# A graph network kernel in eight stages: where attention weights are merged, how blocks end, when a count table is stored, how scores are spread

## The chip, the cores and the metric

One core of a Trainium2 chip runs the whole program. The metric is the device time of one execution in microseconds; the times shown are medians of several executions. The engines are TensorE (PE, with its weight loads as PEld), VectorE (DVE), ScalarE (ACT), GpSimd (POOL) and SyncE (SP), which issues most DMAs. GpSimd issues the indirect DMAs, whose rows are picked by an index table.

## The reference, cut to what matters

The input is 625 nodes of 768 numbers and 20000 directed edges with three types. Eight layers follow one another, each as `x = x + layer(layernorm(x))`. Those that the change touches:

```python
# L0 gnn: GATv2, 8 heads, then 1 head
e = leaky_relu(fs[src] + fd[dst], 0.2)
logits = einsum('ehd,hd->eh', e, attn)
alpha = segment softmax of logits over dst
out = segment_sum(alpha * fs[src], dst)
# L1 gnn: GAT, 8 heads of 128, then 1 head of 768
h = x @ W.T;  e = leaky_relu(a_src[src] + a_dst[dst], 0.2), with a = h . att
# L2 gnn: RGAT, 3 relations, 4 heads, then 1 head
xr = einsum('nd,rdf->rnf', x, W)
alpha = leaky_relu((xr @ q)[type, dst] + (xr @ k)[type, src], 0.2)
# L2 ffn: 32 small experts, whose last two matrices W3 and Wl are multiplied together ahead of time
```

## The kernel before

Nodes are padded to 640 and lie as five row tiles of 128. Edges lie as 160 columns of 128. Since many edges share a node pair, the kernel works on dense 640x640 tables: how often each (dst, src) pair occurs (one table for all edges and one for each type), and for GATv2 the score of each pair.

**Edge stages.** `edge_scores` runs twice, once for each GATv2 layer. GpSimd goes through the 160 edge columns (a step each): it gathers the source rows and the target rows (L690) and, five steps later, scatters the finished scores into the table (L699), after the previous scatter into the same table has landed. VectorE adds the two rows (L725), weighs and reduces them (L735 to L749). Beside this the stage counts pairs: VectorE and ScalarE make one-hot tiles (L731, L796, L799), TensorE multiplies them into PSUM (L822 to L825). The first edge stage has two count passes of 80 steps (C = 2), the second one pass (C = 1). After a pass VectorE copies the counts out of PSUM (`save_counts`) and SyncE stores them.

**Merged score vectors.** Attention scores of a projection are the input times (W times the attention vector). `Merger` makes these products early: SyncE loads a turned weight matrix in six to eight chunks into one buffer (L399), each chunk only after the one before it has landed, and TensorE multiplies 128-column pieces with the vectors (L412). A matrix is an item. `score_vectors` says which matrices belong to which edge stage: two (L0 layer 2) to the first, eight (L1 layers 1 and 2, L2 layers 1 and 2 with three relations each) to the second. `pieces` deals the products over the count passes, in between the one-hot products, with three empty pieces after each item. In the second edge stage half of the pieces lie in the only pass; TensorE does the other half after it. Then follows a loop over the 32 experts of the L2 ffn (L863): SyncE loads W3 and Wl, TensorE multiplies them, ScalarE copies (L813), SyncE stores. In SyncE's list all the item loads stand first, then the two count stores, then a wait for both, then the expert loads. `empty_bank` on VectorE takes the merged vectors out of PSUM, in the second stage ahead of its last two turns of eight steps.

**Attention.** `attend` reads table rows tile by tile, adds the logarithms of the counts, takes the softmax and multiplies with the values. For GAT and RGAT the score of a pair is a sum of a column and a row; `spread` copies each row of scores onto all 128 partitions: TensorE turns the scores, multiplies them with a picking matrix in fp32 (L1520), a slice of 640 numbers at a time, and ScalarE copies each slice out of PSUM (L1532). The four calls have 8, 1, 12 and 3 slices.

Of the kernel before, what the change touches and what calls it, by code (L numbers as in the profile page):

```python
# [5 lines left out]
ALU = mybir.AluOpType  # L6
ACT = mybir.ActivationFunctionType
F32 = mybir.dt.float32
# [6 lines left out]
P = 128  # L15
# [92 lines left out]
def setup(nc, m, g, one):  # L108
# [25 lines left out]
    with ExitStack() as ctx:  # L134
# [11 lines left out]
        with nc.Block() as block:  # L146
# [102 lines left out]
def normalise(nc, m, src, dst, eps, scale=None, shift=None, turned=None, ahead=None, onto=None):  # L249

    with ExitStack() as ctx:
# [7 lines left out]
        with nc.Block() as block:  # L259
# [93 lines left out]
def score_vectors(g, stage):  # L353

    flat = lambda a: a.rearrange("h c -> (h c)")
    if stage == "edges_1":
        return [ScoreVectors("L0_2", [g["L0_gnn_Wos_turned"], g["L0_gnn_Wod_turned"]], [flat(g["L0_gnn_attno"])], factor=0.2)]
    made = [ScoreVectors(f"L1_{k}", [g[f"L1_gnn_W{k}"]], [flat(g[f"L1_gnn_att_src{k}"]), flat(g[f"L1_gnn_att_dst{k}"])], own=(k == 1))
            for k in (1, 2)]
    return made + [ScoreVectors(f"L2_{k}", [g[f"L2_gnn_W{k}_turned"][r] for r in range(3)], [g[f"L2_gnn_k{k}"], g[f"L2_gnn_q{k}"]])  # L360
                   for k in (1, 2)]

class Merger:
# [4 lines left out]
    def __init__(self, nc, m, sb, groups):  # L369
# [9 lines left out]
        self.pieces = [piece for n, (v, _) in enumerate(self.items) for piece in [(n, k) for k in range(v.kk)] + [None] * 3]  # L379
        self.pieces = [None] * 4 + self.pieces  # L380

# [3 lines left out]
    def load(self, sp):  # L385
# [6 lines left out]
        for n, (v, k) in enumerate(self.items):  # L392
            if n:
                sp.wait_ge(self.ready.sem, self.ready.at(n))
            for c in range(v.chunks):
# [3 lines left out]
                sp.dma_start(self.view(v)[:, c], v.turned[k][c * v.r:(c + 1) * v.r]).then_inc(self.turned_in.sem, 16)  # L399
                self.chunks_loaded += 1  # L400
# [40 lines left out]
class Projection:  # L441
# [44 lines left out]
    def run(self, columns, logs=None, clear=False):  # L486
# [20 lines left out]
        with nc.Block() as block:  # L507
# [119 lines left out]
def edge_scores(nc, m, g, coef, heads, grids, passes, saves, vectors, spare):  # L627
# [10 lines left out]
    with ExitStack() as ctx:  # L638
# [37 lines left out]
        LAG = 5  # L676

# [6 lines left out]
        with nc.Block() as block:  # L684
# [29 lines left out]
            def _(dve):  # L714
# [51 lines left out]
                if C == 2:  # L766
# [8 lines left out]
                    dve.wait_ge(counts_out.sem, counts_out.at(16))  # L775
                    save_counts(1, counts)
# [40 lines left out]
            def _(pe):  # L817
# [9 lines left out]
                for n_pass in range(C):  # L827
# [6 lines left out]
                    parts = min((ET // HOTS - 2) // 2, len(merger.pieces))  # L834
                    cuts = [1 + (ET // HOTS - 2) * k // parts for k in range(parts + 1)]
                    pieces = merger.pieces[n_pass * len(merger.pieces) // 2:(n_pass + 1) * len(merger.pieces) // 2]
# [31 lines left out]
            def _(sp):  # L868
# [4 lines left out]
                merger.load(sp)  # L873
                sp.wait_ge(emptied.sem, emptied.at(1))
                sp.dma_start(rows(saves[0]), counts[:]).then_inc(counts_out.sem, 16)
                if C == 2:
                    sp.wait_ge(log_made.sem, log_made.at(1))
                    sp.dma_start(m.logs[3].rearrange("(t p) s -> p t s", p=P), log[:]).then_inc(logs_out.sem, 16)
                    sp.wait_ge(emptied.sem, emptied.at(2))
                    sp.dma_start(rows(saves[1]), counts[:]).then_inc(counts_out.sem, 16)  # L880
                    sp.wait_ge(logs_out.sem, logs_out.at(16))
                else:
# [3 lines left out]
                    for e in range(experts + 1):  # L886
                        if e < experts:
# [12 lines left out]
                sp.wait_ge(counts_out.sem, counts_out.at(32))  # L900
# [6 lines left out]
        counts_out.close(32), merger.close()  # L907
# [12 lines left out]
def attend(nc, m, relations, heads, width, values, out, grids=None, broad=None, near=None, logs=()):  # L920
# [10 lines left out]
    with ExitStack() as ctx:  # L931
# [11 lines left out]
        with nc.Block() as block:  # L943
            @block.sync
            def _(sp):
                for t in range(T):
# [6 lines left out]
                    for k in range(G):  # L953
                        sp.dma_start(cells[k][:, t % 2], grids[k].rearrange("(d s) h -> d s h", s=NP)[rows]).then_inc(c.sem, 16)

# [161 lines left out]
        o_ready.close(U), o_saved.close(U)  # L1117
        if not G:
            s_ready.close(U), s_used.close(U)
            if R > 1:  # L1120
                a_ready.close(U)

def elu_rows(nc, m, rows, bias=None, plus=None, turned=None, ahead=None):

    e_ready, e_done, params, ready = (m.c[k] for k in ("elu_ready", "elu_done", "params", "rows_ready"))
    with ExitStack() as ctx:
# [3 lines left out]
        with nc.Block() as block:  # L1131
# [46 lines left out]
def gat_v2_block(nc, m, g):  # L1178

    with ExitStack() as ctx:  # L1180
# [11 lines left out]
        for layer, (heads, names) in enumerate(((8, ("W1s", "b1s", "W1d", "b1d", "attn1")), (1, ("Wos", "bos", "Wod", "bod", "attno")))):  # L1192
            attn = g["L0_gnn_" + names[4]]
            with ExitStack() as inner:
# [18 lines left out]
                attend(nc, m, 1, heads, D // heads, [fs], out, grids=grids, logs=(3,))  # L1213
# [16 lines left out]
def switch_block(nc, m, g):  # L1230
# [3 lines left out]
    with ExitStack() as ctx:  # L1234
# [11 lines left out]
        with ExitStack() as inner:  # L1246
# [5 lines left out]
            with nc.Block() as block:  # L1252
# [32 lines left out]
        with ExitStack() as inner:  # L1285
# [7 lines left out]
            with nc.Block() as block:  # L1293
# [49 lines left out]
def switch_experts(nc, m, N, chance, passed, send, fetch, wi, wo, E, F, CAP):  # L1343
# [10 lines left out]
    with ExitStack() as ctx:  # L1354
# [8 lines left out]
        with nc.Block() as block:  # L1363
# [132 lines left out]
def spread(nc, m, rows, n, broad):  # L1496

    total = rows.shape[2]
    t_ready, t_saved, o_ready, o_saved, ready = (m.c[k] for k in ("turned", "turned_saved", "mixed", "mixed_saved", "rows_ready"))
    with ExitStack() as ctx:  # L1500
        sb = scratch(nc, m, ctx)
        pick = sb("pick", [total, n, P], F32)
        turned = sb("turned_s", [total, NP], F32)
        with nc.Block() as block:  # L1504
            @block.vector
            def _(dve):
                nc.vector.tensor_copy(pick[:], m.ident[0:total, 0:n].unsqueeze(2).to_broadcast([total, n, P])).then_inc(ready.sem, 1)

            @block.tensor
            def _(pe):  # L1510
                for t in range(T):
                    ins = nc.tensor.transpose(m.psum[0:total, t // 4, (t % 4) * P:(t % 4 + 1) * P], rows[:, t], m.ident[:])
                ins.then_inc(t_ready.sem, 1)
                pe.wait_ge(ready.sem, ready.at(1))
                pe.wait_ge(t_saved.sem, t_saved.at(1))
                for j in range(n):
                    if j >= 2:
                        pe.wait_ge(o_saved.sem, o_saved.at(j - 1))
# [6 lines left out]
            def _(act):  # L1525
                act.wait_ge(t_ready.sem, t_ready.at(1))
                nc.scalar.activation(turned[:, 0:512], m.psum[0:total, 0, :], ACT.Copy)
# [1030 lines left out]
```

## Time and profile before

| | us |
|---|---|
| median of the runs | 4104.39 |
| lowest, highest of 3 runs | 4098.01, 4109.56 |
| the profiled execution | 4102.31 |
| its span (first to last instruction) | 4100.6 |
| TensorE busy | 3037.6 (74%) |
| VectorE busy | 1797.9 (44%) |
| ScalarE busy | 1242.1 (30%) |
| GpSimd busy | 1252.2 (31%) |
| mean granted TensorE clock | 0.873 of full speed |

The busy shares are averages over stages in which different engines work. Times in the views count from the span's start. The first edge stage lies at 142 to 859 us, the second at 1093 to 1812 us. Register, branch, semaphore, drain and DMA-issuing instructions are not counted as busy, and a drain has no row.

### The profile page before, as it was taken

How to read it: one execution, taken by the hardware profiler on the slowest of the kernel's cores; microseconds unless marked ns; L12 is line 12 of the kernel's file. 1: busy time of each engine (PE TensorE's matmuls, PEld its weight loads, DVE VectorE, ACT ScalarE, POOL GpSimd, SP SyncE). 2: the span in 40 equal slices, each digit the busy share in tenths (PEclk: the TensorE clock that was granted, in tenths of full speed). 3: DMA queues.
4: the chain of work that ended last, by engine and by line, in shares of the span. 5: the costliest groups of instructions: out<-in, count | busy, mean ns of one | idle time of the engine just before them, and what ended most of it. 6: DMA issues, size and time to landing. Idle time of an engine off the chain costs nothing. (4 is left out here: it accounts for less than half of the span.)

```text
span 4100.6 us, 41977 instructions
## 1 busy us (share of the span) xinstructions
PE 3037.6 (74%) x12498; PEld 1852.7 (45%) x12498; DVE 1797.9 (44%) x3629; ACT 1242.1 (30%) x1985; POOL 1252.2 (31%) x1118
## 2 busy tenths in 40 slices
PE   4777677756889734553687749789777889889995
PEld 2333233345444433123456425675455545546663
DVE  4588888857366654426357251561321011211111
ACT  0477677734278600111034010550211100000000
POOL 0477677710277777710024000420100000010001
PEclk9999999968989956876789869799888999889998
DMA  7666766642487779954421010111103200135622
GB/s 287 200 189 187 217 193 190 188 155 99 141 251 214 219 241 319 334 189 120 148 74 43 20 64 23 39 45 39 48 5 108 75 33 37 45 137 210 224 99 76
DMA packets 171238, 566.67 MB, mean 138 GB/s; under 512 B 44898, under 2 KB 54498, under 8 KB 167396
## 3 DMA queue, kind: packets, MB, share of 16 engines
q0 software_dynamic: 65840, 275.56, 22.5%
q1 hardware_dynamic: 105268, 289.41, 20.3%
q8 instruction: 77, 1.26, 0.1%
q14 instruction: 53, 0.43, 0.0%
HBM read 566.31 MB, written 69.34 MB: 155 GB/s over the span
## 5 line engine op out<-in xcount | busy, mean ns | idle before, releaser
L822 PE MATMUL psum<-from_hot,to_hot 128*128 128x512 bf16 x2400 | 620.6, 390 | 256.8 <-DVE from_hot L731 189.7
L546 PE MATMUL psum<-weights,HT 128*128 128x384 f32 (+7 forms) x1800 | 569.0, 478 | 29.7 <-DVEq L570 14.5
L690 POOL DMA_INDIRECT source_rows<-from_rows,from_row x320 | 354.2, 1107 | 482.4 <-POOLq L507 385.5
L725 DVE TENSOR_TENSOR summed<-source_rows,target_rows 128x776 f32<-128x776 f32 (+1 forms) x320 | 308.6, 965 | 387.3 <-DMA target_rows<-to_rows,to_row 384.4
L799 ACT ACTIVATE to_hot<-distance,ones 128x640 bf16<-128x640 f16 x480 | 397.4, 828 | 250.9 <-PE psum L825 240.6
L546 PEld LDWEIGHTS psum<-weights,HT 128*128 128x128 f32 x1800 | 338.0, 202 | 259.1 <-issue 72.0
L822 PEld LDWEIGHTS psum<-from_hot,to_hot 128*128 128x128 bf16 x2400 | 215.9, 100 | 527.2 <-issue 169.6
L796 ACT ACTIVATE distance<-iota,minus_to 128x640 f16<-128x640 f16 x480 | 390.0, 813 | 184.8 <-PEq L507 184.8
L966 POOL TENSOR_SCALAR sum_t<-broad,scores 128x640 f32<-128x640 f32 x95 | 181.7, 1919 | 739.4 <-POOLq L1504 638.8
L699 POOL DMA_INDIRECT grid<-score,cell x320 | 350.5, 1095 | 164.0 <-issue 87.5
L690 POOL DMA_INDIRECT target_rows<-to_rows,to_row x320 | 319.4, 998 | 99.1 <-issue 96.7
L1103 PE MATMUL psum<-values,turned_t 128*128 128x192 f32 (+2 forms) x1400 | 290.7, 364 | 19.1 <-PE psum L1089 13.8
L1103 PEld LDWEIGHTS psum<-values,turned_t 128*128 128x128 f32 x1400 | 222.3, 192 | 85.7 <-issue 27.3
L1089 PE MATMUL psum<-ident,probs 128*128 128x128 f32 x825 | 131.4, 302 | 112.9 <-ACT probs L1052 101.7
L2301 POOL DMA_INDIRECT tokens<-H,send x10 | 9.8, 982 | 666.1 <-POOLq L2126 663.4
L412 PE MATMUL psum<-vectors_L,weights_turned 128*128 128x2 f32 (+2 forms) x768 | 123.3, 296 | 109.5 <-DMA weights_turned<-in_L_gnn_W_turned 94.6
L863 PE MATMUL psum<-HT,counts 128*65 128x384 f32 x256 | 121.5, 636 | 101.2 <-DMA HT<-in_L_ffn_Wl 101.2
L824 PE MATMUL psum<-to_hot,from_hot 128*128 128x512 bf16 x480 | 187.2, 390 | 0.0
L731 DVE TENSOR_SCALAR from_hot<-iota,counted 128x640 bf16<-128x640 f16 x480 | 165.6, 382 | 33.8 <-PE psum L825 32.9
L412 PEld LDWEIGHTS psum<-vectors_L,weights_turned 128*128 128x128 f32 x768 | 122.0, 253 | 113.5 <-DMA weights_turned<-in_L_gnn_W_turned 95.1
L1052 ACT ACTIVATE probs<-score_t,top 128x640 f32<-128x640 f32 x165 | 135.8, 827 | 109.9 <-DVE top L1004 109.8
L320 PE MATMUL psum<-ident,H 128*128 128x128 f32 x270 | 51.3, 364 | 158.6 <-DVE H L282 116.9
(363 smaller groups left out, 4059.4 us busy)
## 6 DMA issues: line engine op xcount, KB each, us to landing
gate<-in_L_ffn_w_gate SPq DMA_DIRECT2D x18, 2304.0 KB, 8.7
up<-in_L_ffn_w_up SPq DMA_DIRECT2D x18, 2304.0 KB, 13.7
down<-in_L_ffn_w_down SPq DMA_DIRECT2D x18, 2304.0 KB, 18.8
HT<-in_L_ffn_Wl SPq DMA_DIRECT2D x32, 768.0 KB, 8.5
weights<-in_L_gnn_W SPq DMA_DIRECT2D x8, 2304.0 KB
log_t<-log_counts SPq DMA_DIRECT2D x50, 320.0 KB, 3.3
weights_turned<-in_L_gnn_W_turned SPq DMA_DIRECT2D x36, 384.0 KB, 4.3
grid<-zeros SPq DMA_DIRECT2D x5, 2560.0 KB, 22.0
```

Source lines behind the costliest of these rows:

```text
L412: ins = self.nc.tensor.matmul(self.m.psum[:, self.BANK, first:first + v.n], self.view(v)[:, c, k * P:(k + 1) * P], self.coef[v.key][:, c], ...
L546: ins = nc.tensor.matmul(m.psum[:, 3 * (u % 2) + c, 0:hi - lo], columns[:, k, t * P:(t + 1) * P], weights[:, j % 2, k, lo:hi], start=(k == ...
L690: nc.gpsimd.indirect_dma_start(out=to[:, j], out_offset=None, in_=table, in_offset=bass.IndirectOffsetOnAxis(ap=row[:, n:n + 1], axis=0)). ...
L699: nc.gpsimd.indirect_dma_start(out=grids[k], out_offset=bass.IndirectOffsetOnAxis(ap=m.cell[:, n:n + 1], axis=0), in_=score[:, n % U], in_ ...
L725: added = steps.mark(nc.vector.tensor_tensor(z, source_rows[:, j], target_rows[:, j], ALU.add))
L731: nc.vector.tensor_scalar(from_hot[:, (H * j + c) % HOTS], m.iota16[:], m.counted[:, passes[n_pass], bass.ds(tile, 1)], None, ALU.is_equal ...
L796: nc.scalar.activation(distance[:, j % 2], m.iota16[:], ACT.Abs, bias=m.minus_to[:, bass.ds(tile, 1)]).then_inc(far.sem, 1)
L799: nc.scalar.activation(to_hot[:, j % HOTS], distance[:, j % 2], ACT.Relu, bias=m.ones[:, 0:1], scale=-1.0).then_inc(to_ready.sem, 1)
L822: nc.tensor.matmul(wide(t), to_hot[:, slot, t * P:(t + 1) * P], from_hot[:, slot, 0:512], start=first, stop=last)
L824: nc.tensor.matmul(m.psum[:, T, :], columns, to_hot[:, slot, 0:512], start=first, stop=last)
L966: ins = nc.gpsimd.tensor_scalar(total[:, u % 2, r], broad[:, r * Hn + h], near[:, t, r * Hn + h:r * Hn + h + 1], None, ALU.add)
L1103: ins = nc.tensor.matmul(m.psum[:, 4 + 2 * (u % 2) + c, 0:w], turned[:, u % 2, r, k * P:(k + 1) * P], values[r][:, k, h * width + c * w:h ...
```

## The change

- Every `nc.Block()` becomes `nc.Block(no_gpsimd_drain=True)`, 21 places in the source.
- The three matrices of L2 layer 2 move from the second edge stage to the first, which then has five items, as has the second. A chunk's load no longer waits for the chunk before it.
- In the second edge stage three items lie in the count pass. The two others are loaded ahead of the expert loads 7 and 17 and multiplied ahead of experts 10 and 20. The stores of the counts stand right behind the third item's load in SyncE's list.
- In the first edge stage the second pass's counts are copied to `HT` and not stored there; SyncE stores them in the attention block after it, behind the loads of row tile 2.
- `spread` splits each score into three bf16 parts on VectorE (parts that add up to the fp32 number), turns these, and multiplies with a bf16 picking matrix that sums the three. Even slices are copied by ScalarE, odd ones by VectorE.

```diff
 def score_vectors(g, stage):
+    scored = lambda k: ScoreVectors(f"L2_{k}", [g[f"L2_gnn_W{k}_turned"][r] for r in range(3)], [g[f"L2_gnn_k{k}"], g[f"L2_gnn_q{k}"]])
     if stage == "edges_1":
-        return [ScoreVectors("L0_2", ...)]
+        return [ScoreVectors("L0_2", ...), scored(2)]
...
+    return made + [scored(1)]
 class Merger:
-                if self.chunks_loaded:
-                    sp.wait_ge(self.turned_in.sem, self.turned_in.at(16 * self.chunks_loaded))
+    def load_item(self, sp, n):
+        v, k = self.items[n]
+        if n:
+            sp.wait_ge(self.ready.sem, self.ready.at(n))
+        for c in range(v.chunks):
+            sp.dma_start(self.view(v)[:, c], v.turned[k][c * v.r:(c + 1) * v.r]).then_inc(self.turned_in.sem, 16)
+            self.chunks_loaded += 1
...
 def edge_scores(...):
+        EARLY, LATER = 3, (10, 20)
...
-                    dve.wait_ge(counts_out.sem, counts_out.at(16))
-                    save_counts(1, counts)
+                    dve.wait_ge(logs_out.sem, logs_out.at(16))
+                    save_counts(1, log)
...
                 if C == 1:
-                    for piece in merger.pieces[len(merger.pieces) // 2:]:
-                        if piece is not None:
-                            merger.product(pe, *piece)
                     pe.wait_ge(emptied.sem, emptied.at(1))
                     for e in range(experts):
+                        if e in LATER:
+                            merger.item(pe, EARLY + LATER.index(e))
...
-                merger.load(sp)
+                merger.load_vectors(sp)
+                for n in range(len(merger.items) if C == 2 else EARLY):
+                    merger.load_item(sp, n)
...
-                    sp.wait_ge(emptied.sem, emptied.at(2))
-                    sp.dma_start(rows(saves[1]), counts[:]).then_inc(counts_out.sem, 16)
...
                     for e in range(experts + 1):
+                        if e + 3 in LATER:
+                            merger.load_item(sp, EARLY + LATER.index(e + 3))
 def attend(...):
+                    if late is not None and t == 2:
+                        sp.dma_start(m.counts[late].rearrange("(t p) s -> p t s", p=P), m.HT[:, 0:T]).then_inc(m.c["counts_out"].sem, 16)
 def spread(nc, m, rows, n, broad):
+    K = 3 * n
-        pick = sb("pick", [total, n, P], F32)
-        turned = sb("turned_s", [total, NP], F32)
+        pick = sb("pick", [K, n, P], BF16)
+        turned = sb("turned_s", [K, NP], BF16)
...
+                steps.then(nc.vector.tensor_copy(short[:, 0], x))
+                steps.then(nc.vector.tensor_copy(parts[:, :, 0], short[:, 0]))
+                steps.then(nc.vector.tensor_tensor(rest[:], x, parts[:, :, 0], ALU.subtract))
+                steps.then(nc.vector.tensor_copy(short[:, 1], rest[:]))
+                steps.then(nc.vector.tensor_copy(parts[:, :, 1], short[:, 1]))
+                nc.vector.tensor_tensor(parts[:, :, 2], rest[:], parts[:, :, 1], ALU.subtract).then_inc(split.sem, 1)
+                steps.then(nc.vector.tensor_reduce(chosen[:], m.ident[0:K, 0:K].rearrange("q (r j) -> q j r", r=3), AX_X, ALU.add))
+                nc.vector.tensor_copy(pick[:], chosen[:].unsqueeze(2).to_broadcast([K, n, P])).then_inc(picked.sem, 1)
+                for j in range(1, n, 2):
+                    dve.wait_ge(o_ready.sem, o_ready.at(j + 1))
+                    save(nc.vector.tensor_copy, j)
```

## Rows read from the trace of the kernel before

**Rows 1.** Stretches: us, busy time (instructions) by engine, granted clock, DMA share, GB/s.
```profile
core 0: us, PE busy (x) PEld busy (x) DVE busy (x) ACT busy (x) POOL busy (x), PEclk, DMA share, GB/s
460.00:540.00 80.00, 53.76 (x248) 24.12 (x245) 67.96 (x106) 54.55 (x68) 54.46 (x49) 0.85 0.75 232
540.00:820.00 280.00, 198.84 (x995) 91.94 (x995) 226.40 (x397) 204.06 (x264) 202.53 (x200) 0.99 0.68 189
860.00:974.00 114.00, 89.13 (x600) 79.03 (x600) 77.81 (x242) 67.23 (x162) 0.00 (x0) 0.80 0.33 130
1150.00:1410.00 260.00, 223.14 (x1175) 120.86 (x1173) 159.31 (x373) 192.86 (x250) 203.01 (x188) 0.91 0.76 223
1450.00:1585.00 135.00, 58.62 (x275) 58.35 (x274) 63.33 (x128) 0.00 (x0) 104.51 (x98) 0.50 0.83 267
1585.00:1750.00 165.00, 86.67 (x185) 30.66 (x186) 79.47 (x165) 17.74 (x22) 128.37 (x119) 0.77 0.95 335
2555.00:2584.00 29.00, 26.64 (x53) 15.96 (x53) 1.01 (x2) 9.22 (x15) 0.00 (x0) 0.53 0.00 0
```

**Rows 2.** Instructions in time, end of edge stage 1: start, us, engine, line [idle before].
```profile
839.28 0.96 POOL L699 DMA_INDIRECT grid<-score,cell  x1 [1.87 <-DMA grid<-score,cell]
...
841.68 0.36 SPq L880 DMA_DIRECT2D counts<-counts  x1
842.12 0.96 POOL L699 DMA_INDIRECT grid<-score,cell  x1 [1.87 <-DMA grid<-score,cell]
848.21 0.96 POOL L699 DMA_INDIRECT grid<-score,cell  x1 [5.14 <-DMA grid<-score,cell]
859.61 1.28 ACT L1052 ACT_TABLE_LOAD   x1 [29.63 <-PEq L684]
```

**Rows 3.** Instructions in time, two other block boundaries.
```profile
2554.90 0.15 DVE L611 COPY scores<-psum 128x8 f32<-128x8 f32 x1
2555.36 0.45 PEld L1512 LDWEIGHTS psum<-ident,scores 128*24 128x24 f32 x5 [1.99 <-issue]
...
4063.55 1.03 POOL L2248 DMA_INDIRECT got<-made,fetch  x1 [4.65 <-PEq L2243]
```

**Rows 4.** Instructions in time, edge stage 2 from its counts to its end.
```profile
1435.73 3.49 DVE L781 TENSOR_TENSOR out_rows<-out_rows,counts 128x3200 f32<-128x3200 f32 x1
...
1566.96 0.53 SPq L884 DMA_DIRECT2D counts<-out_rows  x1
1585.21 0.34 SPq L891 DMA_DIRECT2D counts<-in_L_ffn_W  x1
...
1771.62 0.96 POOL L699 DMA_INDIRECT grid<-score,cell  x1 [0.65 <-issue]
...
1812.53 0.36 SPq L952 DMA_DIRECT2D log_t<-log_counts  x1
```

**Rows 5.** Waits of TensorE, its merging after the pass, DMA issues of the page.
```profile
PE psum L863 <- DMA HT<-in_L_ffn_Wl: 101.2, 26, 8.4
PE psum L412 <- DMA weights_turned<-in_L_gnn_W_turned: 94.6, 4, 26.5
...
L412 PE MATMUL psum<-vectors_L,weights_turned 128*128 128x2 f32 (+1 forms) x288 | 62.1, 355 | 94.6 <-DMA weights_turned<-in_L_gnn_W_turned 94.6
...
HT<-in_L_ffn_Wl SPq DMA_DIRECT2D x32, 768.0 KB, 8.5
...
weights_turned<-in_L_gnn_W_turned SPq DMA_DIRECT2D x36, 384.0 KB, 4.3
```

**Rows 6.** Groups by line: count, busy us, mean ns, idle before.
```profile
L824 PE MATMUL psum<-to_hot,from_hot 128*128 128x512 bf16 x480 | 187.2, 390 | 0.0
...
L825 PE MATMUL psum<-to_hot,from_hot 128*128 128x128 bf16 x480 | 106.9, 223 | 0.0
...
L749 DVE TENSOR_TENSOR score<-part,summed 128x8 f32<-128x8 f32 (+1 forms) x320 | 49.6, 157 | 0.7
...
L605 DVE COPY values<-psum 128x768 f32<-128x768 f32 (+1 forms) x40 | 39.6, 991 | 279.0 <-PE psum L546 278.8
...
L1532 ACT ACTIVATE broad<-psum 128x640 f32<-128x640 f32 x24 | 16.9, 704 | 38.6 <-PE psum L1520 38.6
```

More of the change, by code:

```diff
@@ L377, in __init__, with load_vectors @@
         self.chunks_loaded = 0
-        self.pieces = [piece for n, (v, _) in enumerate(self.items) for piece in [(n, k) for k in range(v.kk)] + [None] * 3]
-        self.pieces = [None] * 4 + self.pieces
     def view(self, v):
         return self.buffer[0:v.r, 0:v.chunks * v.kk * P].rearrange("r (j d) -> r j d", j=v.chunks)
-    def load(self, sp):
+    def load_vectors(self, sp):
         for v in self.groups:
@@ L391, in load, with pieces, item @@
                 at += vector.shape[1]
[L392 to L395, printed above, removed]
-                if self.chunks_loaded:
-                    sp.wait_ge(self.turned_in.sem, self.turned_in.at(16 * self.chunks_loaded))
-                sp.dma_start(self.view(v)[:, c], v.turned[k][c * v.r:(c + 1) * v.r]).then_inc(self.turned_in.sem, 16)
-                self.chunks_loaded += 1
+    def load_item(self, sp, n):
[5 more added lines that the diff above has]
+            self.chunks_loaded += 1
+    def pieces(self, first, last):
+        made = [piece for n in range(first, last) for piece in [(n, k) for k in range(self.items[n][0].kk)] + [None] * 3]
+        return [None] * 4 + made if first == 0 else made
+    def item(self, pe, n):
+        for k in range(self.items[n][0].kk):
+            self.product(pe, n, k)
     def product(self, pe, n, k):
@@ L506, in run @@
         stores = 0
-        with nc.Block() as block:
+        with nc.Block(no_gpsimd_drain=True) as block:
             @block.sync
@@ L682, in narrow @@
             return m.psum[:, T + t // 4, (t % 4) * P:(t % 4 + 1) * P]
-        with nc.Block() as block:
+        with nc.Block(no_gpsimd_drain=True) as block:
             @block.gpsimd
@@ L917, in edge_scores, with attend @@
             m.c["zeros_out"].close(16 * m.clearing)
[L920 removed]
+def attend(nc, m, relations, heads, width, values, out, grids=None, broad=None, near=None, logs=(), late=None):
     R, Hn = relations, heads
@@ L942, in attend @@
         turned = sb("turned_t", [P, 2, R, NP], F32)
-        with nc.Block() as block:
+        with nc.Block(no_gpsimd_drain=True) as block:
             @block.sync
@@ L1130, in elu_rows @@
         row = sb("row", [P, D], F32)
-        with nc.Block() as block:
+        with nc.Block(no_gpsimd_drain=True) as block:
             @block.sync
@@ L1251, in switch_block @@
             junk = sb2("junk", [P, D], F32)
-            with nc.Block() as block:
+            with nc.Block(no_gpsimd_drain=True) as block:
                 @block.sync
@@ L1362, in switch_experts @@
         two = lambda v: v.rearrange("p (c n) -> p c n", c=2)
-        with nc.Block() as block:
+        with nc.Block(no_gpsimd_drain=True) as block:
             @block.gpsimd
@@ L1543, in finish_rows @@
         row = sb("row", [P, width], F32)
-        with nc.Block() as block:
+        with nc.Block(no_gpsimd_drain=True) as block:
             @block.sync
@@ L1650, in quant_block @@
         column = lambda a: a.rearrange("(h o) -> h o", o=1)
-        with nc.Block() as block:
+        with nc.Block(no_gpsimd_drain=True) as block:
             @block.sync
@@ L1778, in top_two @@
         share = sb("share", [P, T, 2], F32)
-        with nc.Block() as block:
+        with nc.Block(no_gpsimd_drain=True) as block:
             @block.vector
@@ L2053, in gcn_block @@
             projections[layer - 1].run(m.HT)
-            with nc.Block() as block:
+            with nc.Block(no_gpsimd_drain=True) as block:
                 if layer == 1:
@@ L2125, in route_two @@
         spread_ = lambda a: a.to_broadcast(shape)
-        with nc.Block() as block:
+        with nc.Block(no_gpsimd_drain=True) as block:
             @block.sync
@@ L2296, in send_and_share @@
         two = lambda v: v.rearrange("p (c n) -> p c n", c=2)
-        with nc.Block() as block:
+        with nc.Block(no_gpsimd_drain=True) as block:
             @block.gpsimd
@@ L2366, in expert_tiles @@
         two = lambda v: v.rearrange("p (c n) -> p c n", c=2)
-        with nc.Block() as block:
+        with nc.Block(no_gpsimd_drain=True) as block:
             @block.sync
```

73 lines of the change are left out of this document (44 added, 29 removed).

## The prediction

> **What bounds the kernel now.** I began with the chain of waits, but it reaches back only to the last barrier: every stage is a block of its own, and at a block's end all five engines meet. So the kernel is a sum of blocks, and in each the question is which engine arrives last. For that I read the busy times by stretch, then the instructions in order of time around block ends, then who waited for whom.
>
> The two edge stages (142 to 859 us and 1093 to 1812 us) take 35% of the span. In both GpSimd issues three indirect DMAs a step (two gathers, one scatter), 160 steps. Its count in a stretch gives the step: 200 instructions in 540 to 820 are 66.7 steps, 4.20 us each; 188 in 1150 to 1410 are 4.15 us; 98 in 1450 to 1585 are 4.13 us; 119 in 1585 to 1750 are 4.16 us [rows 1]. The DMA share in these stretches goes from 0.68 to 0.95, and the step does not move: GpSimd's own issue paces the stage, not the transfers. Only in 460 to 540, where VectorE empties the counts and makes the logs and two large stores leave, is it 4.90 us.
>
> Edge stage 1 ends on GpSimd. The last scatter starts at 848.21, after an idle of 5.14 us that its predecessor's landing ended; the two before it came at 839.28 and 842.12. What differs is the count store issued at 841.68. After the last scatter, done at 849.17, nothing of the program runs until 859.61 [rows 2]. A boundary without GpSimd work costs 0.31 us, from 2555.05 to 2555.36 [rows 3].
>
> Edge stage 2 ends on SyncE and the expert loop instead: GpSimd's last scatter is done at 1772.58, the next stage starts at 1812.53. The loop could only start at 1585.21, although its inputs were made at 1439.2 (1435.73 plus 3.49) [rows 4]: between them TensorE merged four more attention matrices, waiting 94.6 us for their loads in four waits and working 62.1 us, and SyncE's count stores stood behind these loads in its program. In the loop TensorE waits 101.2 us for expert weights [rows 5].
>
> **The change part by part.** The profiled execution took 4102.3 us, 1.7 over its span and 2.1 under the median of the runs shown (4104.4); I sum against the 4102.3.
>
> *Late count store.* With the spacing of 842.12 - 839.28 = 2.84 the last scatter would start at 844.96 instead of 848.21: -3.2. The store now leaves in the attention stage after it, behind the loads of row tile 2 on SyncE's queue. That stretch has a DMA share of 0.33 [rows 1], so it hides; uncovered it would delay one tile's loads by some 6 us, for VectorE. Only two later tile loads stand behind it.
>
> *Stage 2.* The load and product of three matrices move to stage 1, one moves out of the exposed stretch into the loop, and the two last are dealt at experts 10 and 20. The counts are ready at 1439.2; their stores landed in 18.2 us (1566.96 to 1585.21) [rows 4], so the loop starts near 1457. It took 1585 to 1812, 227 us, or 7.1 us an expert. Its two matrices are 12 loads of 384 KB, as much as six of its 768 KB loads [rows 5]: at most 6 x 7.1 = 43 us, and 31 us if the products (62.1 us for four) lie in the open. It ends at 1757 at the latest, before GpSimd at 1772.6. VectorE waits for the last matrix before its last two turns, at step 144 (1093 + 144 x 4.15 = 1691); expert 20 comes near 1457 + 20 x 7.1 + 43 = 1642, so neither VectorE nor the scatters queued behind its scores wait. GpSimd becomes the end: 1772.6 + 1.9 landing + 0.3 barrier = 1774.8 against 1812.5. That is -38; bounds -35 (a landing under load, as the 5.14 us in rows 2) and -42 (the tail's scatters get faster when the loop is gone).
>
> *Stage 1 takes the matrices on.* Three more, 18 loads of 384 KB, and all five whole, six loads at once where one ran at a time; 108 more small products on TensorE, which is busy 199 of 280 us there; three more tiny VectorE copies at the end, under the scatters. SyncE's first count store and the log store now stand behind the fifth load, which waits for the fourth matrix: piece 37 of 49, so halfway in the second pass. VectorE asks for the log store only at the stage's end, some 170 us later. The step does not react to DMA load [rows 1], so the value is near 0; the other end is the 4.90 us of 460 to 540 for one such stretch a matrix: a matrix of six loads of 4.3 us [rows 5] is 26 us or 6 steps, times 0.7 is 4.3 us, for three more 13, for all five 22. I take +3.
>
> [...]
>
> *Spread.* 24 slices in four blocks. ScalarE copied each in 0.70 us and waited 38.6 us for TensorE in all: 55.5 us, 2.31 a slice [rows 6]. Afterwards two PSUM slots run side by side, even slices on ScalarE, odd on VectorE, 4 + 1 + 6 + 2 = 13 pairs. [...] So 1.85 us, 24 us in all. Ahead of the transposes stand six VectorE steps of some 0.2 us (0.157 and a semaphore) [rows 6], 4.8 us over four blocks; the new pick copy lies beside ScalarE's copies. 55.5 - 24 - 4.8 = 27: -27. Bounds: chain 1.3 us, -34; 2.5 us and twice the steps, -13.
>
> Sum: -8.5 - 1 - 3.2 - 38 + 3 - 27 = -74.7, so 4027.6; I say 4028.
>
> **The rivals.** *The loop stays last.* If the experts with gathers beside them and 4.7 MB more take 9 us each, the loop ends at 1457 + 32 x 9 + 43 = 1788 instead of 1774.8; for it TensorE's 101.2 us of waits, against it that 7.1 us was measured at a share of 0.95 already. Time 4041. *The drain is not gone*, only moved to GpSimd's next work, or the option does something else: then stage 1 keeps 8.5, the last block 1, and stage 2, now ending on GpSimd, pays 8.5: 4046. Against it: after stage 1 GpSimd has nothing to do for 230 us. [...] *Slower than before*: whole loads fill the queue so that the gather step in stage 1 goes from 4.20 to the 4.90 us seen once, for all 160 steps: +112, 4140. It decides from 4.2 + 74.7 / 160 = 4.67 us a step. For it the stretch 460 to 540; against it that matrices are in flight in some 150 of 700 us only, and 0.95 in stage 2.
>
> **How the numbers follow.** Forecast 0.73; its own range is 4012 to 4050: the lower end has drain, tail and spread all at their better bounds (-10, -42, -34), the upper end the spread and the loads halfway to their worse ones or beyond (-15, +13), loop last 0.07, drain 0.08, half share 0.06, slower 0.04, others 0.02. The range takes in the rivals but the slower one: 4008 to 4054. A change of 0.3%, 12 us, is about what a measurement of this kernel can tell from none: faster 0.94, same 0.02, slower 0.04.
>
> **What would show it.** Right: no gap over 3 us between the last scatter of stage 1 and the next stage; no 5 us idle before that scatter; the first expert load near 1445 of the new trace (1457 less stage 1's 12), and GpSimd's scatter as the last work of stage 2; a slice's wait of ScalarE for TensorE well under 1 us. Wrong: a step above 4.3 us in stage 1, stage 2 again ending on ScalarE and a store, or six VectorE steps taking over 3 us.

## The result, and the profile after

The changed kernel took 4036.84 us (median of 4 runs, 4033.65 to 4040.32) against 4106.98 us of the kernel before beside it (4 runs): ratio 0.9828, interval 0.9809 to 0.9847, 70 us less. Five more runs of it, made later, gave 4044.90 (4025.61 to 4054.21), ratio 0.9853 (0.9828 to 0.9879). All nine have the median 4039.7. The prediction was 4028 in a range of 4008 to 4054.

The profiled execution took 4040.32 us, its span 4038.6; 62 us below that of before. Measured from barrier to barrier, three places make up 70 us: edge stage 1 went from 717.0 to 721.8 us (+4.8), edge stage 2 from 719.0 to 671.5 (-47.4), the four spread blocks from 20.1, 4.7, 28.6 and 9.2 to 10.9, 4.6, 13.8 and 5.9 (-27.4). The blocks that the change hardly touches took 8 us more in this execution. So the total came out nearly as predicted, but stage 1, forecast 9 us shorter, grew.

The end of edge stage 1 after the change, instructions in time, GpSimd and then SyncE (start, us, engine, line, idle before); it answers to [rows 2]:

```profile
858.11 0.96 POOL L706 DMA_INDIRECT grid<-score,cell  x1 [1.87 <-DMA grid<-score,cell]
860.94 0.96 POOL L706 DMA_INDIRECT grid<-score,cell  x1 [1.87 <-DMA grid<-score,cell]
863.77 0.96 POOL L706 DMA_INDIRECT grid<-score,cell  x1 [1.87 <-DMA grid<-score,cell]
...
866.25 0.33 SPq L964 DMA_DIRECT2D log_t<-log_counts  x1
```

The last scatters stand 2.83 us apart, no store disturbs them, and from the end of the last one (864.73) to the next stage are 1.52 us instead of 10.44.

Edge stage 2 from its counts to its end, the same view; it answers to [rows 4]:

```profile
1441.20 3.49 DVE L788 TENSOR_TENSOR out_rows<-out_rows,counts 128x3200 f32<-128x3200 f32 x1
1444.72 0.38 SPq L895 DMA_DIRECT2D counts<-out_rows  x1
1453.34 0.35 SPq L904 DMA_DIRECT2D counts<-in_L_ffn_W  x1
...
1718.30 3.31 SPq L910 DMA_DIRECT2D combined<-counts  x2
...
1769.20 0.96 POOL L706 DMA_INDIRECT grid<-score,cell  x1 [0.30 <-issue]
1771.78 0.35 SPq L964 DMA_DIRECT2D log_t<-log_counts  x1
```

The expert loop starts 8.65 us after its inputs are made instead of 146, its last stores leave at 1718, and GpSimd's scatter ends the stage, 1.62 us before the next.

That engines wait at the end of a block is seen in the trace of before. Ahead of edge stage 2 the last rows are a copy of VectorE, done at 1090.28, and a store of SyncE issued at 1090.31; then nothing until 1093.54, where four engines go on within 0.7 us, each at a line of its own, ScalarE after 86.38 us of idleness and GpSimd after 245.05:

```profile
1093.54 0.38 SPq L871 DMA_DIRECT2D out_rows<-counts  x1
1093.59 0.56 DVE L751 TENSOR_SCALAR low<-attn_row 128x768 f32<-128x768 f32 x1 [3.31 <-PEq L507]
1093.82 0.83 ACT L796 ACTIVATE distance<-iota,minus_to 128x640 f16<-128x640 f16 x1 [86.38 <-PEq L507]
...
1094.22 0.98 POOL L690 DMA_INDIRECT source_rows<-from_rows,from_row  x1 [245.05 <-POOLq L507]
```

Behind stage 1 SyncE and ScalarE start at the same time, 859.61, and behind stage 2 at 1812.53, although GpSimd had been done there for 39.95 us. After the change it is 866.25 for both and 1771.78 for both, ScalarE after 17.53 and 50.53 us of idleness. So an engine that is done early waits there for the last. The drain shows by the same gap: from the last scatter to the next stage are 10.44 us before and 1.52 in b_nodrain, 1.52 after and 10.43 in drain. Inside a block the waits of one engine for another are in the page of before: TensorE's for VectorE's one-hot tiles (L731) come to 189.7 us.

What went the other way is in the middle of stage 1. Stretches of the kernel after (us, busy time and instructions by engine, granted clock, DMA share, GB/s), to be held against [rows 1]:

```profile
460.00:540.00 80.00, 55.16 (x273) 26.56 (x276) 70.08 (x109) 54.65 (x68) 60.27 (x53) 0.89 0.63 175
540.00:820.00 280.00, 209.00 (x1038) 103.28 (x1064) 216.92 (x381) 197.20 (x256) 196.13 (x188) 0.95 0.71 208
1150.00:1410.00 260.00, 213.00 (x1115) 112.00 (x1139) 156.87 (x376) 194.95 (x252) 202.70 (x189) 0.95 0.72 211
1585.00:1750.00 165.00, 76.43 (x207) 34.78 (x205) 82.58 (x169) 13.72 (x17) 127.87 (x119) 0.71 0.90 309
```

In 540 to 820 GpSimd got through 188 instructions instead of 200: 62.7 steps of 4.47 us where there were 66.7 of 4.20. In stage 2 the step did not change: 189 against 188 in 1150 to 1410, 119 and 119 in 1585 to 1750. From the first to the last gather stage 1 took 700.1 us instead of 683.3.

Where much of the 16.8 us arises is seen around the fifth matrix, whose six loads leave at 687.4 to 690.2, with the two first-pass stores right behind (690.75 and 691.24). GpSimd's instructions in time:

```profile
685.31 0.99 POOL L706 DMA_INDIRECT grid<-score,cell  x1 [0.30 <-issue]
...
689.94 1.02 POOL L706 DMA_INDIRECT grid<-score,cell  x1 [1.00 <-DMA grid<-score,cell]
...
696.42 1.14 POOL L706 DMA_INDIRECT grid<-score,cell  x1 [2.77 <-DMA grid<-score,cell]
...
703.25 0.99 POOL L706 DMA_INDIRECT grid<-score,cell  x1 [3.15 <-DVE score L756]
...
710.38 0.99 POOL L706 DMA_INDIRECT grid<-score,cell  x1 [3.60 <-DVE score L756]
```

Three steps of 6.5 to 7.1 us instead of 4.2: each scatter waits for the one before it, which lands late. The view names VectorE for the last two waits, but the score that leaves at 703.25, the 122nd, was made at 686.76; so what came last was the landing. The other matrices leave the same mark, one or two steps of 5.5 to 6.9 us and some smaller ones. Means over eight steps, mostly 4.2 to 4.4 us, are 4.84, 4.70, 4.61 and 5.16 at the second to the fifth matrix (and 4.69 and 4.68 where the second count pass begins).

### The profile page after: what moved, and what is told of

Read it like the earlier page. It is cut to its first block and busy times, and to the rows that moved or that the text cites. A ratio compares the mean times of both kernels' runs of the same rounds, so it can differ in the third digit from the quotient of the medians.

```text
span 4038.6 us, 41975 instructions
## 1 busy us (share of the span) xinstructions
PE 2986.1 (74%) x12361; PEld 1810.5 (45%) x12450; DVE 1807.6 (45%) x3668; ACT 1234.4 (31%) x1974; POOL 1257.5 (31%) x1118
## 5 line engine op out<-in xcount | busy, mean ns | idle before, releaser
L697 POOL DMA_INDIRECT target_rows<-to_rows,to_row x320 | 327.7, 1024 | 99.5 <-issue 93.7
L1105 PEld LDWEIGHTS psum<-ident,probs 128*128 128x128 f32 x825 | 105.0, 157 | 169.7 <-ACT probs L1068 153.0
L610 DVE COPY values<-psum 128x768 f32<-128x768 f32 (+1 forms) x40 | 39.6, 991 | 280.3 <-PE psum L551 280.3
```

Of the source, the lines that this page charges most:

```text
L697: nc.gpsimd.indirect_dma_start(out=to[:, j], out_offset=None, in_=table, in_offset=bass.IndirectOffsetOnAxis(ap=row[:, n:n + 1], axis=0)). ...
L1105: ins = nc.tensor.transpose(m.psum[:, b, (c % 4) * P:(c % 4 + 1) * P], probs[:, u % 2, r, c * P:(c + 1) * P], m.ident[:])
```

## The experiments

Three theories for stage 1 were put against one another. A: six loads at once delay the scatters, and one table passes the delay on. B: it is the bytes, in whatever form. C: it is the two stores behind the fifth matrix. The table gives the results; stages are taken between their barriers, from one profiled execution each. Ratios are to the kernel before, run beside them.

| run | median us (runs) | ratio, interval | stage 1 | stage 2 |
|---|---|---|---|---|
| before | 4106.98 (4) | | 717.0 | 719.0 |
| after | 4036.84 (4) | 0.9828, 0.9809 to 0.9847 | 721.8 | 671.5 |
| noloads | 4026.63 (4) | 0.9821, 0.9795 to 0.9848 | 705.7 | 677.7 |
| serial1 | 4045.02 (5) | 0.9850, 0.9823 to 0.9877 | 717.8 | 679.2 |
| dup | 4040.19 (4) | 0.9842, 0.9824 to 0.9859 | 725.8 | 683.4 |
| two_tables | 4002.89 (4) | 0.9756, 0.9732 to 0.9779 | 686.7 | 676.8 |
| stores | 4030.90 (4) | 0.9821, 0.9804 to 0.9837 | 720.5 | 682.4 |
| deal53 | 4022.08 (5) | 0.9810, 0.9795 to 0.9824 | 706.5 | 678.3 |
| deal53_again | 4022.19 (5) | 0.9808, 0.9784 to 0.9831 | 707.8 | 674.1 |
| after_again | 4044.90 (5) | 0.9853, 0.9828 to 0.9879 | 722.3 | 676.6 |
| drain | 4052.11 (5) | 0.9867, 0.9841 to 0.9892 | 725.7 | 690.7 |
| b_nodrain | 4095.94 (12) | 0.9977, 0.9958 to 0.9995 | 709.8 | 723.3 |
| spread_act | 4040.98 (4) | 0.9834, 0.9806 to 0.9861 | 722.5 | 678.5 |
| b_spread | 4070.00 (4) | 0.9913, 0.9890 to 0.9936 | 729.7 | 722.6 |

Runs of one kernel lie up to 36 us apart, so most of these kernels are told apart by their stages and not by the medians. A stage moves by itself too: b_spread's stage 1 is that of the kernel before, yet it took 729.7 us instead of 717.0, in the longest of its four runs (4086.18; the others 4069.71 to 4070.24). A single stage that differs by less than this proves little without the steps inside it.

**The three matrices left unloaded (noloads).**

```diff
...
-                for n in range(len(merger.items) if C == 2 else EARLY):
+                for n in range(2 if C == 2 else EARLY):
                     merger.load_item(sp, n)
```

> The changed kernel without the loads of the three matrices of L2 layer 2 in edge stage 1; their products are made with the matrix that is in the buffer, so that the merged vectors of L2 layer 2 are wrong. Theory A: the stretches with 4.70, 4.61 and most of the 5.16 us a step go (8 steps each, 3.6 + 2.9 + 4 to 7 us above 4.25), the one with 4.84 us stays: stage 1 about 710 us, time 4026. Theory B, if it is the products on TensorE: nothing changes, 4037. Theory B, if it is the bytes: as A. Theory C: the stores now leave near 490 and 531 us as before, stage 1 loses only the 5.16 stretch, 714 us and 4030.

Stage 1 lost 16.1 us, and from the first to the last gather it took 684.0 us, as in the kernel before. The products were still made, so they cost nothing visible; nor does TensorE's granted clock, which is 0.96 in 540 to 820 here and 0.95 in the changed kernel. It is the transfers. The stores, which leave at 495.7 and 533.0 here, have steps of 6.6 beside the one and 6.3 and 6.9 beside the other.

**The loads one after another again (serial1).**

```diff
         for c in range(v.chunks):
+            if self.one_by_one and self.chunks_loaded:
+                sp.wait_ge(self.turned_in.sem, self.turned_in.at(16 * self.chunks_loaded))
             sp.dma_start(...)
...
+        merger.one_by_one = C == 2
```

> The changed kernel, but in edge stage 1 a chunk of a matrix is again loaded only after the chunk before it has landed. Theory A: six loads at once hold up the landing of the gathers and of the scatter, and since every scatter of stage 1 waits for the one before it (one table), the four stretches of eight steps with 4.84, 4.70, 4.61 and 5.16 us a step fall back to 4.2 to 4.4; stage 1 goes from 721.8 to about 708 us and the time from 4037 to 4023. Theory B: what costs is the number of bytes and products that stage 1 took on, in whatever form; the loss is only spread out and the time stays at 4037 (4033 to 4041). Theory C: it is the first pass's two stores, which now stand behind the fifth matrix; then only the stretch with 5.16 is slow before and after, and the time falls by 8 us at most, less the stores' part, to about 4031.

Theory A's form of it falls. Stage 1 is 4 us shorter, not 14, and the eight-step means stay at 4.58, 4.72 and 4.58. GpSimd's scatters in time while the fourth matrix is loaded in this kernel (its six loads leave at 579.2 to 603.0):

```profile
582.75 1.01 POOL L709 DMA_INDIRECT grid<-score,cell  x1 [0.52 <-issue]
...
587.96 1.48 POOL L709 DMA_INDIRECT grid<-score,cell  x1 [1.09 <-DMA grid<-score,cell]
...
593.67 1.08 POOL L709 DMA_INDIRECT grid<-score,cell  x1 [1.71 <-DMA grid<-score,cell]
...
598.38 1.19 POOL L709 DMA_INDIRECT grid<-score,cell  x1 [0.31 <-issue]
...
603.94 0.99 POOL L709 DMA_INDIRECT grid<-score,cell  x1 [1.84 <-DMA grid<-score,cell]
```

Four steps of 4.7 to 5.7 us instead of two of 5.5 and 6.4: the same loss in smaller pieces.

**The matrices loaded twice (dup).**

```diff
+        if self.twice is not None and n >= 2:
+            for c in range(v.chunks):
+                if c % 3 == 0 and (n > 2 or c):
+                    sp.wait_ge(self.again.sem, self.again.at(16 * (v.chunks * (n - 2) + c)))
+                sp.dma_start(self.twice[0:v.r, c % 3], v.turned[k][c * v.r:(c + 1) * v.r]).then_inc(self.again.sem, 16)
...
```

> The changed kernel, but in edge stage 1 each of the three matrices of L2 layer 2 is loaded a second time, into a buffer that nothing reads: 6.9 MB more, nothing else. Theory B (bytes): again 11 to 16 us, stage 1 about 734 us, time 4050. Rival (each time that the queue is full, one scatter lands late, however much is queued): stage 1 stays within 3 us of 718 to 722 and the time at 4037 to 4040.

The stage as a whole, 4 us over the changed kernel's, lies between the two theories: by itself it doesn't decide. The stretches do. Here are the 35 us in which the fourth matrix passes, in noloads (where it doesn't), after, dup and two_tables, one line each (two_tables is 14 us earlier by then):

```profile
575.00:610.00 35.00, 25.40 (x120) 11.41 (x119) 27.25 (x49) 24.53 (x32) 25.30 (x25) 0.92 0.67 182
```
```profile
575.00:610.00 35.00, 24.27 (x114) 11.30 (x116) 26.61 (x48) 23.68 (x31) 22.63 (x23) 0.90 0.74 236
```
```profile
575.00:610.00 35.00, 23.01 (x106) 10.80 (x109) 23.42 (x43) 20.68 (x27) 20.94 (x21) 0.92 0.84 288
```
```profile
565.00:600.00 35.00, 25.30 (x124) 11.59 (x123) 27.61 (x50) 25.20 (x34) 27.42 (x25) 0.95 0.79 252
```

GpSimd's instructions in these 35 us go 25, 23, 21 for no load, one and two: each load of the matrix costs two instructions, two thirds of a step, about 3 us. The same count in 685 to 725, where the fifth passes, is 29, 24, 21 (between the first two lie the stores, too). In the eight-step means the second load adds 3.7 us at the third matrix, 3.4 at the fourth and 3.5 at the fifth (10.6 of the 11 to 16 expected); other steps gave most of it back in this execution, for a reason that isn't shown.

**A second table for odd steps (two_tables).**

```diff
-                grids = [m.grid] if heads == 8 else m.grid1
+                grids = [m.grid, m.grid_odd] if heads == 8 else m.grid1
...
```

> The changed kernel, but in edge stage 1 the scatters of odd steps go to a second table, which nothing reads: half of the scores of layer 1 are left out. A scatter then waits for the last but one, as in edge stage 2. Theory A: the late landings are no longer passed on to GpSimd; the stretches with 4.61 to 5.16 us a step fall to 4.3 or less, and since GpSimd's waits for a landing (52 us in 38 waits) go to what edge stage 2 shows (6 us), stage 1 gets shorter by 15 to 45 us, I say 25: time 4012. Theory B (gathers late by themselves, VectorE waits for them): the slow stretches stay above 4.5, and only the waits between them and at the end go, some 10 us: 4027.

The fourth line above is this kernel: the same 2.3 MB pass, at a DMA share of 0.79, and 25 instructions get through, as many as without the load. The means at the four matrices are 4.17, 4.33, 4.20 and 4.12, and the stage is 35 us shorter, more than expected, since the waits that every landing makes go too. GpSimd's waits in stage 1 of the kernel after, then with two tables (waiting for: us in total, times, longest):

```profile
POOL grid L706 <- DMA grid<-score,cell: 52.2, 38, 3.3
...
POOL grid L706 <- DVE score L756: 11.4, 4, 3.6
```
```profile
POOL grid_odd L706 <- DMA grid<-score,cell: 4.0, 13, 0.3
POOL grid L706 <- DMA grid_odd<-score,cell: 3.0, 5, 1.8
```

Landings are late with two tables as well: from the issue of a second gather to VectorE's addition up to 8.2 us pass while the fourth matrix is loaded, as in the changed kernel, instead of 4.7. So a transfer by itself doesn't lengthen the step here; a late landing does, where the next scatter must wait for it. That is the difference between the stages: stage 2 scatters into two tables in turn.

**The stores earlier (stores).**

```diff
-                for n in range(len(merger.items) if C == 2 else EARLY):
+                for n in range(3):
                     merger.load_item(sp, n)
...
+                    for n in range(3, len(merger.items)):
+                        merger.load_item(sp, n)
```

> The changed kernel with edge stage 1's first-pass stores (counts, logarithms) right behind the third matrix in SyncE's list instead of behind the fifth, so that they leave near 490 and 531 us as before the change. Theory B (bytes cost the same wherever they pass): the stretch with 5.16 us a step falls to 4.6 to 4.7 (-4), the two with 4.69 and 4.68 rise to 4.9 (-0 to +4 in all): no change in the time, 4037, 3 us either way. Theory C (the pile of a matrix and both stores behind one another is what costs): stage 1 loses 8 us, 4029.

Stage 1 moved by 1.3 us: theory C falls. The mean of 5.16 became 4.64, and the stretch with the stores rose from 4.69 and 4.68 to 4.83 and 4.83. The median of 4030.9, from runs between 4024 and 4047, can't tell the two apart.

**The matrices back in stage 2 (deal53, deal53_again, after_again).**

```diff
-        return [ScoreVectors("L0_2", ...), scored(2)]
+        return [ScoreVectors("L0_2", ...)]
-    return made + [scored(1)]
+    return made + [scored(1), scored(2)]
-        EARLY, LATER = 3, (10, 20)
+        EARLY, LATER = 5, (6, 13, 20)
```

> The changed kernel, but the three matrices of L2 layer 2 stay in edge stage 2: five items in its count pass, the three others ahead of experts 6, 13 and 20. Theory B (each matrix of 2.3 MB that passes while GpSimd works costs stage 1 some 4 us, because a scatter there waits for the one before it in the only table, and stage 2 with its two tables doesn't pay): stage 1 falls to about 706 us, as without these loads, stage 2 stays at 672 to 679, since its loop ended some 47 us before GpSimd and gets one item more, some 25 us: 16 us less, 4021. Rival 1, stage 2 pays for the bytes as well: 4037 again. Rival 2, the loop becomes the last in stage 2 or VectorE waits for the eighth matrix ahead of its last two turns: stage 2 above 690, 4037 or more.

> The changed kernel with the three matrices of L2 layer 2 left in edge stage 2 (five items in the pass, three in the loop), once more: stage 1 at 706, stage 2 at 676 to 683, 13 to 16 us below the changed kernel: 4022. If the first result was an accident of the steps, the two kernels meet within 5 us.

> The changed kernel once more, beside the next one on the same chip. Its first profile had edge stage 2 at 671.5 us, five kernels with the same stage 2 had 676.8 to 683.4: I expect about 679 here, and edge stage 1 at 718 to 722; time 4037. If 671.5 is the kernel's own, it is seen again within 2 us.

Both times 4022; the second time the changed kernel, run beside it on the same chip, took 4044.90. It is the fastest version that computes everything. Stage 1 is 14 to 16 us shorter and stage 2 takes the three matrices within its usual 672 to 683 us. So what stage 2 gained came from its own new order, the earlier stores and the merging dealt into pass and loop, and not from handing three matrices to stage 1; which part of that order it was, no run tells. The end of stage 2 in deal53 (the loop's last stores are issued from 1713.5):

```profile
1713.49 11.43 SPq L910 DMA_DIRECT2D combined<-counts  x2
...
1752.10 0.96 POOL L706 DMA_INDIRECT grid<-score,cell  x1 [0.30 <-issue]
1754.66 0.35 SPq L964 DMA_DIRECT2D log_t<-log_counts  x1
```

The loop still ends 28 us before GpSimd. after_again had stage 2 at 676.6: the 671.5 of the first profile was at the lower edge of what this stage does.

**The drain (drain, b_nodrain).**

```diff
-        with nc.Block(no_gpsimd_drain=True) as block:
+        with nc.Block() as block:
```

> The changed kernel with the GpSimd drain back in all 21 blocks. Theory A (a block that ends on a scatter pays the whole drain, 8.9 us in stage 1 before): stage 1 plus 9, stage 2 plus 9, since it ends on GpSimd now, the last expert tile block plus 1: 4037 goes to 4056. Rival: the drain's work is done anyway and is only put down to another place without it, then 4037 to 4040; or stage 2 hides it, 4046.

> The kernel before with the GpSimd drain taken out of all 21 blocks and nothing else. Theory: edge stage 1 loses 9 us (10.44 us between the last scatter and the next stage become about 1.5), edge stage 2 ends on the expert loop and loses nothing, the last blocks lose 0 to 1: 4104 becomes 4095. Rival: the drain's work comes back at GpSimd's next instructions: the stage loses 9 us and another block gains them, 4104.

With the drain back in the changed kernel both edge stages pay it, as their last scatters and the next stage show (instructions in time):

```profile
858.00 0.96 POOL L706 DMA_INDIRECT grid<-score,cell  x1 [1.87 <-DMA grid<-score,cell]
869.39 0.34 SPq L964 DMA_DIRECT2D log_t<-log_counts  x1
...
1779.04 0.96 POOL L706 DMA_INDIRECT grid<-score,cell  x1 [0.30 <-issue]
1790.49 0.36 SPq L964 DMA_DIRECT2D log_t<-log_counts  x1
```

10.43 and 10.49 us against 1.52 and 1.62: 17.8 us together. The time rose by 12 (over the 4039.7 of all nine runs), less than its own runs spread, so it is the rows that show it. Taken out of the kernel before, the drain gave 9 us at the end of stage 1 (849.67 plus 0.96 to 852.15, so 1.52 again) and nothing in stage 2, which ended on the loop: 4095.94, as expected, 2 to 17 us less by its interval: the drain's time did not come back whole elsewhere.

**The spread (spread_act, b_spread).**

```diff
-                for j in range(1, n, 2):
-                    dve.wait_ge(o_ready.sem, o_ready.at(j + 1))
-                    save(nc.vector.tensor_copy, j)
...
-                for j in range(0, n, 2):
+                for j in range(n):
                     act.wait_ge(o_ready.sem, o_ready.at(j + 1))
```

> The changed kernel, but ScalarE copies all slices of a spread and VectorE none. Theory D (bf16 products are what shortens a spread): with two PSUM slots TensorE's 0.6 us for a slice lie beside the 0.70 us copy of the slice before, so a pair takes about what it takes with both engines, 1.5 to 1.7 us: the spread of 12 slices stays at 13.4 to 14.5 us, the time within 2 us. Rival (the dealing to two engines does it): products and copies alternate, 1.3 to 1.5 us a slice, the block of 12 goes from 13.8 to about 20 us and all four together gain 12.

> The kernel before with the new spread and nothing else: the four spread blocks go from 20.1, 4.7, 28.6 and 9.2 us to 10.9, 4.6, 13.8 and 5.9, 27 us together; 4103 becomes 4076. Rival: the stage behind, whose engines then start at another clock, gives some of it back: 4080 to 4090.

The spread of 12 slices by line: the changed kernel's two copy lines, then ScalarE alone (count, busy us, mean ns, idle before):

```profile
L1530 DVE COPY broad<-psum 128x640 f32<-128x640 f32 x6 | 4.9, 824 | 5.9 <-PE psum L1561 5.9
L1572 ACT ACTIVATE broad<-psum 128x640 f32<-128x640 f32 x6 | 4.2, 704 | 4.9 <-PE psum L1561 4.9
```
```profile
L1569 ACT ACTIVATE broad<-psum 128x640 f32<-128x640 f32 x12 | 7.8, 701 | 1.6 <-PE psum L1558 1.6
```

TensorE's products for the same 12 slices, before in fp32 (two records a product) and after in bf16:

```profile
2557.02 25.93 PE L1520 MATMUL psum<-turned_s,pick 24*128 24x320 f32 x48 [0.93 <-ACT turned_s L1528]
```
```profile
L1561 PE MATMUL psum<-turned_s,pick 36*128 36x320 bf16 x24 | 8.0, 458 | 2.3 <-ACT turned_s L1569 0.9 <-DVE broad L1530 0.9 <-ACT broad L1572 0.3
```

With both engines each has a slot of its own and waits 0.8 us for TensorE after each copy, while its slot is filled again. ScalarE alone hardly waits, and the block takes 12.8 us instead of 13.8. The dealing to two engines gives nothing; the bf16 products, 8.0 us instead of 25.9, give it all. Put into the kernel before, the new spread takes 10.9, 4.6, 13.3 and 6.2 us, 27.6 less, and the time fell by 26 to 45 us (its interval).

## Why the prediction was right, and where it was not

The total came within 9 us of the forecast because two terms were off in opposite directions, by 8.9 and 5.8 us. That is luck, although either error alone would have left the time in the range.

*Stage 1 takes the matrices on: wrong.* The step as the prediction put it was "The step does not react to DMA load [rows 1], so the value is near 0 [...] I take +3". The rows for it (4.15 and 4.16 us at shares of 0.76 and 0.95) are of stage 2, where a scatter waits for the last but one; stage 1 waits for the last. The trace of before had the sign of it, in GpSimd's waits for a scatter's landing in stage 1 and in stage 2 (us in total, times, longest):

```profile
POOL grid L699 <- DMA grid<-score,cell: 49.0, 33, 5.1
```
```profile
POOL grid L699 <- DMA grid<-score,cell: 16.1, 34, 3.7
```

In the first pair of profiles the steps of stage 1 grew by 16.8 us. Six kernels with the three matrices took 695.2 to 701.1 us from the first to the last gather, mean 698.5; six without them 683.3 to 696.1, mean 686.6: 11.9 us, 4.0 a matrix. The 696.1 is b_spread's and lies among those with the matrices; the other five lie between 683.3 and 686.4, and without it the difference is 13.8. The bound that I kept for the range, 4.3 us a matrix and 13 for three, was the right size, although the stretch from which I took it was slow for another reason: where the second pass begins a step takes 4.7 us with neither matrix nor store near (the changed kernel), and 4.95 and 4.97 with the stores (noloads).

*Stage 2: right in its mechanism, short in size.* The loop started at 1453.3 (8 us later than the 1445 named) and ended far ahead of GpSimd. Forecast -38, the first profiles gave -47.4. Ten kernels with the new end and no drain lie between 671.5 and 683.4, mean 677.8; three of before between 719.0 and 723.3, mean 721.6: -43.8. About 40 us are the wait for the loop: from the last scatter to the next stage it was 39.95, 42.69 and 41.05 us in the three, and is 1.6 now. The rest is in the last scatters, 11.8 us from the last pair of gathers to the end of the last scatter instead of 16.5, which stood only in the better bound (-42).

*Drain in stage 1 and late store: right.* -8.9 (10.44 to 1.52) for -8.5, and -3.2 by the scatters' spacing for -3.2. The attention stage that takes the store over shows no loss, 113.5 us for 113.7 at the same mean granted clock of 0.80. *Drain elsewhere: right in the main.* GpSimd's idle time ahead of the last block is 4.65 us [rows 3] in all three kernels with the drain and 3.17 in all eleven without. Counted from its start to the end of the program the first pair is equal (41.71 and 41.69 us); the three have the mean 41.8, the eleven 41.0, between 40.5 and 41.9: -0.8 for -1.

*Spread: right*, -27.4 for -27. No run shows the 1.85 us a pair of which the 24 us are made: a pair took 1.63 us, the six VectorE steps 1.5 us for about 1.2 (2509.31 to 2510.81), and ScalarE's wait per slice was 0.80 us, under the 1 us named. That VectorE's copies were needed for it was wrong.

With the measured sizes the sum is -8.9 - 3.2 - 0.8 - 43.8 + 11.9 - 27.4 = -72.2, against -70 of the first comparison. The range held a slip: the three better bounds named for its lower end give 4015; 4012 needs the loads of stage 1 at 0 as well.

*The rivals.* The chances hold 0.06 for a half share. No run shows one: with the same bytes and a second table the step stays at 4.1 to 4.3, so no lasting share of the gathers is lost. What the loads change is the landing of a gather, up to 8.2 us instead of 4.7 (from the issue of the second gather to VectorE's addition). Why the landings are late stays open. The slower rival did not come: the mean step was 4.40 us, under its 4.67. The loop did not stay last, and the drain did not reappear. That the extra 16.8 us would show as "a step above 4.3 us in stage 1" had been named as a sign of error, and did.

## What to carry to other kernels

Ask of a loop that seems deaf to transfer load which wait in it would hear a late landing: with two tables in turn the landing has a step to spare (GpSimd waited 7.0 us in stage 1 for scatters to land), with one it has none (52.2 us), and evidence from the one does not hold for the other. Put background loads beside the loop that has the slack; here, where a chain passes delays on, the bytes cost much the same at once and in pieces (stage 1: 721.8 and 717.8 us). A time that fits is no proof of its mechanism, and two errors can cancel.

## What the hardware showed beside

A GpSimd drain after 480 indirect DMAs made 8.9 us between the last scatter and the barrier, in every kernel that had it there: 10.43 to 10.49 us with it, 1.51 to 1.62 without. Ahead of the last block it made 1.5 us (4.65 and 3.17).

The runs of the changed kernel spread over 29 us. Between its two profiled runs lie 14.7, and one block makes 9 of these: the first attention stage took 113.5 us in the profile of the changed kernel and 104.4 in that of after_again. 890 to 900 us in the first profile, then in after_again:

```profile
890.00:900.00 10.00, 9.10 (x41) 7.98 (x41) 5.26 (x14) 3.69 (x9) 0.00 (x0) 0.50 0.28 94
```
```profile
890.00:900.00 10.00, 8.49 (x69) 7.45 (x68) 9.01 (x26) 7.42 (x18) 0.00 (x0) 1.00 0.60 223
```

The granted clock starts the stage at 0.50 in both (865 to 880 us), while TensorE is idle, for 20.36 us up to 878.13 in the first profile and 21.11 up to 878.08 in after_again; it is back at 1.00 from 890 us in after_again and only after 910 in the first profile (0.96 in 910 to 920), where TensorE was busy 9.1 to 9.4 of every 10 us from 880 on. In the other kernels this block lies between 103.9 and 115.3 us. What decides the moment stays open.

Left open too: whether one table would do if a scatter waited for the last but one, since edges that share a cell write the same number. It wasn't tried, as two writes to one cell could then be in flight at once.
